# Router logits by four column groups, a copy and one turn, in a graph layer with a mixture of experts

## What was changed

Before, route made four products, each with a block of turned rows as the weights (128 x 128) and the router's turned weights moving (32 columns). Now the router's weights (128 x 32) are the weights of each of the four products, each product goes to its own 32 columns of the array, and the turned rows move (128 columns). The four results lie under each other in PSUM, expert by row. ScalarE copies them to SBUF, and TensorE turns them once into the layout of before. VectorE's part of route then follows. The turn is a new step named logits, one step behind route, and the steps rank, mark, choose, experts and emit move one step on. `PLACED` moves with them, and the constants that count from it are one less.

```diff
         step(at, "message", n)
         step(at + 4, "flip", n)
         step(at + 5, "route", n)
-        step(at + 7, "rank", n)
-        step(at + (11 if n < NR - 1 else 10), "mark", n)
-    PLACED = at + 10
-    FIRST_GROUP = PLACED + 8
+        step(at + 6, "logits", n)
+        step(at + 8, "rank", n)
+        step(at + (12 if n < NR - 1 else 11), "mark", n)
+    PLACED = at + 11
+    FIRST_GROUP = PLACED + 7
...
-    assert at + 7 < end
+    assert at + 8 < end
     step(at, "message", m)
     step(at + 4, "flip", m)
     step(at + 5, "route", m)
-    step(at + 7, "choose", m)
+    step(at + 6, "logits", m)
+    step(at + 8, "choose", m)
     steps_at.setdefault(end, []).extend([
         ("experts", m, 0), ("message", n), ("experts", m, 1), ("flip", n), ("experts", m, 2),
-        ("route", n), ("experts", m, 3), ("choose", n), ("emit", m)])
+        ("route", n), ("experts", m, 3), ("logits", n), ("choose", n), ("emit", m)])
...
+        scores = room2(P)
...
# ScalarE
+            def logits(n):
+                act.wait_ge(f_scores, n + 1)
+                nc.scalar.activation(scores, pm[:, 0:P], ACT.Copy).then_inc(f_scores_kept, 1)
...
# VectorE, route(n), now called in the step logits
-                chain(nc.vector.tensor_tensor(logit[:, :, :], pm[:, 0:B * E].rearrange("p (b e) -> p b e", b=B),
+                chain(nc.vector.tensor_tensor(logit[:, :, :], pm[:, P:P + B * E].rearrange("p (b e) -> p b e", b=B),
...
-                    elif what == "route":
+                    elif what == "logits":
                         route(*n)
...
# TensorE
             def route(n):
                 pe.wait_ge(f_y_t, n + 1)
                 for b in range(B):
-                    ins = nc.tensor.matmul(pm[:, b * E:b * E + E], y_t[n % 2][:, b * P:b * P + P], rw_t[:, :],
+                    ins = nc.tensor.matmul(pm[E * b:E * b + E, 0:P], rw_t[:, :], y_t[n % 2][:, b * P:b * P + P],
                                            start=True, stop=True)
-                ins.then_inc(f_logits, 1)
+                ins.then_inc(f_scores, 1)
+
+            def logits(n):
+                pe.wait_ge(f_scores_kept, n + 1)
+                nc.tensor.transpose(pm[:, P:P + B * E], scores, ident[:, :]).then_inc(f_logits, 1)
```

More of the change, by code:

```diff
@@ L153, in gnn_ffn_kernel @@
         step(at + 5, "route", n)
-        step(at + 7, "choose", n)
+        step(at + 6, "logits", n)
+        step(at + 8, "choose", n)
         for c in range(QUARTERS):
-            step(at + 8, "experts", n, c)
-        step(at + 9, "emit", n)
-        FIRST_GROUP = max(FIRST_GROUP, at + 10)
+            step(at + 9, "experts", n, c)
+        step(at + 10, "emit", n)
+        FIRST_GROUP = max(FIRST_GROUP, at + 11)
     for k in range(GROUPS + 2):
@@ L361, in gnn_ffn_kernel @@
         f_y_t = sem("f_y_t")
+        f_scores = sem("f_scores")
+        f_scores_kept = sem("f_scores_kept")
         f_logits = sem("f_logits")
@@ L434, in _ @@
             for k in range(GROUPS):
-                at = PLACED + 9 + 2 * k if k < RING else max(PLACED + 9 + 2 * RING, FIRST_GROUP + AHEAD + k - RING + 2)
+                at = PLACED + 8 + 2 * k if k < RING else max(PLACED + 8 + 2 * RING, FIRST_GROUP + AHEAD + k - RING + 2)
                 loads_at.setdefault(min(at, end), []).append(k)
@@ L677, in _ @@
                         flip(*n)
+                    elif what == "logits":
+                        logits(*n)
                     elif what == "choose":
```

## What the kernel has to compute

```python
def gnn(H, A, W):
    d = jnp.sum(A, axis=1) ** (-0.5)
    return relu((d[:, None] * A * d[None, :]) @ H @ W)

def ffn(xf):
    logits = xf @ router_w.T + router_b
    idx = jnp.argmax(logits, axis=-1)
    h = relu(jnp.einsum('nd,ndh->nh', xf, jnp.take(W1, idx, axis=0)) + jnp.take(b1, idx, axis=0))
    return relu(jnp.einsum('nh,nhd->nd', h, jnp.take(W2, idx, axis=0)) + jnp.take(b2, idx, axis=0))

x = x + gnn(layernorm(x), adj, L0_gnn_W)
x = x + ffn(layernorm(x))
```

## Where the time went without the edit

| what | value |
|---|---|
| time, median of 3 runs | 1180.92 us (1179.28 to 1186.35) |
| the profiled execution's own time | 1184.73 us |
| its span | 1183.0 us |
| mean granted TensorE clock | 0.962 |
| TensorE busy (weight loads apart) | 1044.0 us, 88% (776.4 us, 66%) |
| VectorE busy | 738.8 us, 62% |
| ScalarE busy | 680.1 us, 57% |
| DMA, mean | 339 GB/s |

### Profiler output for the unedited kernel

The page is one execution under the profiler, slowest core; times in us unless marked ns, Lnnn a source line. Parts: engine busy times, 40 slices in busy tenths (PEclk is TensorE's granted clock), DMA queues, the critical chain, the costliest instruction groups (busy, mean ns, idle before and its releaser), DMA issues.

```text
span 1183.0 us, 14908 instructions
## 1 busy us (share of the span) xinstructions
PE 1044.0 (88%) x4660; PEld 776.4 (66%) x4660; DVE 738.8 (62%) x1412; ACT 680.1 (57%) x2208; POOL 202.8 (17%) x312
## 2 busy tenths in 40 slices
PE   0225588899999999999999999999999999989986
PEld 0214467788888888888888888864555554445554
DVE  4666677677787686865768675546665565324353
ACT  5878888889898687876778676611111010013342
POOL 1000000000000000001101010023322332117775
PEclk9966869899999999999999999999999999998999
DMA  9999999999999988989999988678889888799930
GB/s 375 428 428 427 427 403 418 381 423 410 406 406 380 399 323 344 359 315 368 351 387 352 358 330 328 240 253 302 288 292 310 305 298 294 276 352 338 344 112 19
DMA packets 76944, 400.70 MB, mean 339 GB/s; under 512 B 10140, under 2 KB 32894, under 8 KB 60480
## 3 DMA queue, kind: packets, MB, share of 16 engines
q1 hardware_dynamic: 53280, 355.93, 78.3%
q0 software_dynamic: 11616, 32.13, 8.0%
q10 hardware_dynamic: 11968, 11.68, 3.1%
HBM read 376.55 MB, written 25.24 MB: 340 GB/s over the span
## 4 chain that ended last, share of the span: by engine, by line
PE 68%; DMA 16%; ACT 12%; DVE 2%; issue 2%; POOL 0%; ACTq 0%; SPq 0%; DVEq 0%; POOLq 0%
PE bank L922 39%; PE bank L937 20%; DMA raw<-in_adj 12%; ACT discard L594 10%; DMA prod<-sorted_rows 3%; PE bank L968 1%; PE bank L982 1%; PE banks_two L1065 1%; PE bank L1081 1%; PE banks_two L1049 1%; PE bank L1037 1%; PE bank L1027 1%; PE bank L976 1%; ACT root L581 0%; DVE prod L721 0%
## 5 line engine op out<-in xcount | busy, mean ns | idle before, releaser
L594 ACT ACTIVATE discard<-raw 128x512 bf16<-128x512 f32 x920 | 564.9, 616 | 55.1 <-DMA raw<-in_adj 54.3
L922 PE MATMUL bank<-turned,g 128*128 128x256 f32 x2120 | 491.6, 389 | 9.1 <-DVE turned L721 8.8
L922 PEld LDWEIGHTS bank<-turned,g 128*128 128x128 f32 x2120 | 410.8, 195 | 68.2 <-DVE turned L721 10.4
L721 DVE STREAM_TRANSPOSE turned<-raw 128x1024 f32<-128x1024 f32 x265 | 308.2, 1210 | 56.3 <-DMA raw<-in_adj 47.7
L937 PE MATMUL bank<-turned,g 128*128 128x512 f32 x608 | 283.7, 605 | 0.8 <-ACT prod L576 0.8
L937 PEld LDWEIGHTS bank<-turned,g 128*128 128x128 f32 x608 | 108.6, 191 | 106.0 <-issue 103.0
L594 ACT ACTIVATION_READ_ACCUMULATOR discard<-raw 128x1 f32 x920 | 173.0, 188 | 0.0
L477 POOL TENSOR_TENSOR pairs<-part 128x16 f32<-128x16 f32 x32 | 6.7, 209 | 669.8 <-ACT discard L594 669.8
L922 PE MATMUL bank<-prod,g 128*128 128x256 f32 x464 | 112.2, 385 | 2.9 <-DVE prod L721 2.9
L922 PEld LDWEIGHTS bank<-prod,g 128*128 128x128 f32 x464 | 88.6, 192 | 16.7 <-DVE prod L721 4.5
L550 POOL DMA_INDIRECT out<-raw,turned x88 | 88.7, 1008 | 48.8 <-issue 26.2
(11 more groups left out here) (132 smaller groups left out, 656.3 us busy)
## 6 DMA issues: line engine op xcount, KB each, us to landing
raw<-in_adj SPq DMA_DIRECT2D x128, 2048.0 KB, 10.3
turned<-in_adj_t SPq DMA_DIRECT2D x152, 512.0 KB, 4.9
sorted_rows<-no_row POOLq DMA_DIRECT2D x22, 514.0 KB, 14.6
prod<-sorted_rows ACTq DMA_DIRECT2D x22, 514.0 KB, 9.1
xs<-in_x POOLq DMA_DIRECT2D x32, 256.0 KB, 6.9
raw<-in_pack SPq DMA_DIRECT2D x88, 80.5 KB, 4.8
out<-raw,turned POOLq DMA_INDIRECT x88
turned<-in_L_ffn_W POOLq DMA_DIRECT2D x2, 512.0 KB, 7.7
```

What stands on the lines that cost most here:

```text
L594: nc.scalar.activation(discard[:, k % 2, :], raw[:, n % RAW, i, :], ACT.Copy, accum_out=part[:, s % 2, u, i, q:q + 1])\
L721: nc.vector.transpose(dst, src[:, :, :, p[2] % TQ, :]).then_inc(piece_turned, 1)
L922: ins = nc.tensor.matmul(bank[:, HROWS * u:HROWS * u + HROWS], g[:, t, b, :], slot(p)[:, b, :], start=(b == groups[0] and i in opens), sto ...
```

## A guess before measuring

TensorE was taken to bound the kernel while routing runs between second-pass pieces, waiting at flips for VectorE. 1180.9 + 20.6 (steps) + 1.7 (first group) + 2.5 (tail) = 1205.7 us; forecast 1205, range 1197 to 1211.

## Measured

Slower: a run takes 1.6% more time than it did.

| | median | runs | ratio to before (95% interval) |
|---|---|---|---|
| before | 1181.99 us | 1179.28 to 1186.35 | |
| changed | 1202.43 us | 1197.88 to 1205.44 | 1.016 (1.0134 to 1.0185) |

The kernel became slower by 1.6%, about 20 us.

The account below looks back on a forecast made before the run.

Parts of the forecast that it names:

- The term of the steps: Twelve strips' flips: rank products one step later, so TensorE waits about 2.1 instead of 0.36 us; 12 x 1.72 = 20.6 us.
- Route: Four narrow products and one turn per strip: 0.1 us more or 0.2 less, at most 3 us over 16 strips, taken as nothing.
- The strongest way to a kernel not slower: VectorE's chain shortens or overlaps, flip waits no longer; column groups at once save 0.4 us in 16 strips; about 1178 us.
- The tail: Last strip: the turn and VectorE's six operations become exposed behind the other strip's expert products, copy aside; about 2.5 us.
- The first group's wait: Behind strip 13, whose scatter comes a step later: the first group waits for its rows, about 1.7 us.

## Review

### Why the prediction was right, and where its sizes were off

**Main cause: a step number, not the router.** Between the rank products of a strip and the flip of the next, VectorE works one chain (ranks, then the next strip's norm) that takes 9.5 us in the kernel before and after alike. The change moves the rank products one step later but leaves the flip in its step, so TensorE has four pieces of 1.72 us to multiply meanwhile instead of five, and its products stand idle at the flip for 1.44 us in each of twelve strips, 17.3 us in all. The prediction said so, and the runs show it from three sides: with the steps alone moved in the kernel before, the same 17.3 us of idle products appeared and it took 1204.65 us against 1184.1; with the step put back and all new operations kept it took 1189.57; with four of VectorE's operations (0.9 us) moved out of the chain, in the changed kernel, each strip became 0.90 us shorter and the kernel took 1189.73.

**The term of the steps was too large.** It was sized as 12 x 1.72 = 20.6 us, on the reading that TensorE already waited 0.36 us a strip. That 0.36 us was a wait of the weight load alone. The products of the last piece ran until 888.68 while the rows came before 888.21, so some of the piece that moved away had been slack, and the products wait 1.44 us now and not the 2.1 forecast. With the steps alone moved, the twelve strips cost 17.7 us more, 1.47 each. The Trainium skill ("PSUM — Partial Sum Buffer", Engine vs sequencer instructions) says that TensorE's queue lets a weight load overlap products in flight, while products start and end in program order. The trace agrees on the overlap: in the kernel before, the flip's weight load began at 888.21, under products that ran until 888.68.

**Route was taken as costing nothing, and gives back 0.23 us a strip at the later step.** The eight passes of the four products took 0.97 us before and 0.43 after in the timelines, and the turn 0.27; with the steps alike, the period is 17.98 us with the new route and 18.21 with the old one, 2.7 us over twelve strips. That is just beyond the 0.2 us allowed for. But it holds only where the rank products come a step later. With the rank step where it was before, the period is 16.97 us with the new route and 16.75 with the old one, as the rank products then wait 0.29 us for the one-hots, and the kernel took 1189.57 us against 1184.1. At neither step did the kernel with the new route come out faster than the kernel before (1.016 and 1.0043 times its time). The strongest way to a kernel not slower was priced at about 1178 us; its own terms, 0.4 us in each of 16 strips and the tail's 2.5 us, give 1177.0. The Trainium skill ("TensorEngine Tiling (Array Packing)", When to Use Tiling) names this very form, swapping the operands and splitting the columns four ways where the moving side has 32 columns; the trace agrees that the products get shorter (0.43 against 0.97 us), and that the copy and the turn which the swap asks for here stay behind them.

**The tail was sized for its wait alone, and its end was not looked at.** About 2.5 us were forecast for the last strip's turn and VectorE's six operations behind the other strip's products. Up to the last strip's experts it was 2.2 us in the profiled execution. Two things were not foreseen there. First, the last strip's experts took 18.82 instead of 15.83 us there at a granted clock of 0.83 of full speed (below). Second, the kernel before did not end with this chain: its span ended 8.9 us after VectorE's last operation, and 9.6 us after GpSimd's last scatter. With the steps alone moved it is 9.6 us after the last scatter again. In the changed kernel the scatters ended 14.8 us later than before and the dense chain 26.3 us later, and the span grew by 19.8: the dense chain overtook the scatters and used up about 6.5 us of slack. So, if the scatters alone ended the kernel, 14.8 of the 19.8 us would remain, and 5.0 are what the dense chain adds to that. The tail's additions thus count only in part; with the turn put ahead of the last expert products, the two tail stretches fell by 2.0 and 3.0 us and the median came to 1199.97 us. That the scatters' completion is what ends the kernel before is not shown by itself: it rests on the 9.6 us found twice, and 9.7 with the turn put ahead; no run took the scatters away.

**The first group's wait** was put at 1.7 us, for the later scatter of strip 13. The stretch grew by 2.6 us, and two parts of it can be told apart. From strip 13's flip to its last scatter it was 16.4 us before and 17.9 after, 1.5 us more; with the steps alone moved it was 18.1, with the rank step put back 16.6. So this part is the step's, and its size was near. From that scatter to the first group's turn it was 11.1 us before and 12.2 after, but 9.7 to 12.8 over the six kernels profiled, whatever their steps: the other 1.1 us lie within that spread. The transfer of 14.35 us that was read as the first group's wait ended at 1054.62 us, behind that group's turn at 1045.99; the wait ahead of this turn was 0.72 us before and 3.57 after.

**The groups behind it were taken as unchanged,** and grew by 2.3 us. Their products were busy for 90.5 us instead of 87.4, at a mean granted clock of 0.93 instead of 0.96, while their idle time fell by 0.8 us. With the steps alone moved and the old route, the clock there was 0.93 too, so it is not tied to the new route; what it follows stays open. The new route does add a wait of 1.6 us there, of the turn of the last strip but one for ScalarE's copy, which had been set aside; the kernels with the old route have none.

So the forecast of 1205 us came near 1202.43 partly by luck, because terms cancelled. In the profiled executions the 19.8 us are 15.0 in the twelve strips (20.6 forecast), 4.4 around strip 13 and in the groups (1.7 forecast), 5.2 in the tail (2.5 forecast) and 1.6 in the first pass, which the change does not touch, less 6.5 us of slack at the end that was not looked at.

### What to carry to other kernels

In a list of steps that several engines share, moving an entry one step is a change of its own: count the work that remains on the waiting engine between the chain's start and its user, and compare it with the chain's length. Put the new step into slack, or shorten the other engine's chain with work that nobody waits for; four operations moved here gave back over 10 us. Before adding up a tail, look for a second chain that ends the kernel, as the first microseconds added may be free.

### What the runs showed of the hardware that was not expected

- A weight load that waits is not a product that waits. In the kernel before, the load of the flip waited 0.36 us while the last piece's products still ran; only lines of PE itself are idle time of the array.
- In the tail TensorE is idle for 2.27 us, multiplies for 0.42 and is idle for 0.69 more. Around the end of this idle time the granted clock fell in the profiled executions of two kernels and not in that of a third; why is not shown. In the windows below (us, then busy times and counts, then the granted clock, DMA share and GB/s) the last strip's experts run at a mean granted clock of 0.83 in the changed kernel, where products of 512 columns take 1.22 us at the lower level of 1.2 GHz for a while; with VectorE's chain made shorter, and the same 2.27 us of idle ahead of them, at 1.00. With the turn put ahead, without that idle time, it was 1.00.

The changed kernel:

```profile
1181.55:1200.37 18.82, 18.10 (x85) 11.74 (x85) 6.69 (x9) 6.09 (x9) 5.16 (x6) 0.83 0.05 15
```

The changed kernel with the rank step put back, which had the same idle time and also fell:

```profile
1166.41:1185.11 18.70, 17.97 (x85) 11.62 (x85) 6.70 (x9) 6.10 (x9) 5.16 (x6) 0.83 0.05 15
```

The changed kernel with VectorE's chain made shorter:

```profile
1171.14:1186.97 15.83, 15.11 (x85) 10.50 (x85) 6.70 (x9) 6.10 (x9) 5.55 (x6) 1.00 0.06 18
```

The changed kernel with the turn ahead of the last expert products:

```profile
1180.19:1196.03 15.84, 15.11 (x85) 10.50 (x85) 6.79 (x9) 6.10 (x9) 7.21 (x7) 1.00 0.06 18
```
